# Attention loop of a fused decoder layer: scores issued two quads ahead, query heads seven ahead, exponentials before output highs, output lows one quad later

## The edit

LEAD goes from 6 to 7 and a second constant, SOON = 2, is the distance at which scores and row maxima run ahead. ScalarE takes the exponentials of quad n + 1 before the output highs of quad n - 2. VectorE takes the output lows of quad n - 3 at the head of step n, just behind the reciprocals; before, it took those of quad n - 2 behind the maximum. Additions to x now stand behind the wave's parts in VectorE's step. The absorption of a head group, and the load of its weights in later chunks, come one step earlier.

```diff
@@ -74,9 +74,10 @@
 WAVE_STARTS = (4, 18)
 MCOL = 128 + 2 * QR2 + KVLR + 2 * DR
 VCOL = KVLR + D
-LEAD = 6
-FIRST_BANKS = (4, 5, 6, 7, 4, 6)
-FIRST_FREE = (0, 0, 0, 0, 1, 3)
+LEAD = 7
+SOON = 2
+FIRST_BANKS = (4, 5, 6, 7, 4, 6, 5)
+FIRST_FREE = (0, 0, 0, 0, 1, 3, 2)
 Y_SLOTS = (2, 3)
 FCOL = 2 * KT * 128 + D
 STAGES = 2
@@ -539,9 +540,9 @@
             for n in range(NQ):
                 c, k = n // BQ, n % BQ
                 if n + LEAD < NQ:
-                    swap_halves(n + LEAD, n % 2)
+                    swap_halves(n + LEAD, (n + LEAD) % 2)
                 if c == 0:
-                    if k % BC == 2 and k // BC + 2 < NG:
+                    if k % BC == 1 and k // BC + 2 < NG:
                         grp = k // BC + 2
                         sp.wait_ge(mw_done, 2 * grp + 2)
                         if grp + 1 < NG:
@@ -720,12 +721,12 @@
                     scale_probs(n)
                 if n + LEAD - 1 < NQ:
                     take_sine(n + LEAD - 1)
-                ahead = n + 11
+                ahead = n + LEAD + 5
                 if ahead % BC == 0 and BQ <= ahead < NQ:
                     load_mw(ahead // BQ, ahead % BQ // BC)
                 if c and k % BC == 0 and n < NQ:
                     load_wo(c, k // BC)
-                if c == 0 and k % BC == 1 and k // BC + 2 < NG:
+                if c == 0 and k % BC == 0 and k // BC + 2 < NG:
                     for i in range(2 * (k // BC + 2), 2 * (k // BC + 3)):
                         rot_parts(i, i)
                 if c == NCH - 1 and k == 6:
@@ -906,7 +907,8 @@
             recurrence_constants()
             for job in range(HG, LEAD):
                 take_query(job)
-            negative_max(0)
+            for n in range(SOON):
+                negative_max(n)
 
 
             wave = Linked(dve, wave_chain)
@@ -1112,25 +1114,26 @@
                 c, k = n // BQ, n % BQ
                 if n < NQ:
                     invert_sums(n)
+                if n > 2:
+                    outputs_low(n - 3)
                 if n + LEAD < NQ:
                     take_query(n + LEAD)
-                if n + 1 < NQ:
-                    negative_max(n + 1)
+                if n + SOON < NQ:
+                    negative_max(n + SOON)
                 for w, part in wave_parts(DVE_MID_SLOTS, n):
                     dve_part(w, part)
-                if n > 1:
-                    outputs_low(n - 2)
                 if c == 0 and k % BC == 3:
                     wo_low(k // BC)
-                if c == 0 and k % BC == 1 and k // BC + 2 < NG:
+                if c == 0 and k % BC == 0 and k // BC + 2 < NG:
                     for i in range(2 * (k // BC + 2), 2 * (k // BC + 3)):
                         mw_low(i, i, bank(ABSORB_BANK)[:, 4 * KVLR * (i % 2):])
+                for w, part in wave_parts(DVE_SLOTS, n):
+                    dve_part(w, part)
                 for m in range(KT):
                     if k % BC == Y_SLOTS[m] and BC <= n < NQ:
                         add_outputs(n // BC - 1, m)
-                for w, part in wave_parts(DVE_SLOTS, n):
-                    dve_part(w, part)
-
+
+            outputs_low(NQ - 1)
             for m in range(KT):
                 add_outputs(NCH * NG - 1, m)
 
@@ -1336,17 +1339,17 @@
                     probs_out(n - 2)
                 if c == 0 and k % BC == 3:
                     wo_high(k // BC)
-                if c == 0 and k % BC == 1 and k // BC + 2 < NG:
+                if c == 0 and k % BC == 0 and k // BC + 2 < NG:
                     for i in range(2 * (k // BC + 2), 2 * (k // BC + 3)):
                         mw_high(i, bank(ABSORB_BANK)[:, 4 * KVLR * (i % 2):])
                 if c == NCH - 1 and k == 6:
                     high_piece(0)
                 for w, part in wave_parts(ACT_SLOTS, n):
                     act_part(w, part)
+                if n + 1 < NQ:
+                    exponentials(n + 1)
                 if n > 1:
                     outputs_high(n - 2)
-                if n + 1 < NQ:
-                    exponentials(n + 1)
 
             act.wait_ge(y_added, TOTAL)
 
@@ -1609,7 +1612,18 @@
             pe.wait_ge(cast_set, 1)
             for job in range(HG, LEAD):
                 queries(job)
-            scores(0)
+            for n in range(SOON):
+                scores(n)
+
+            def absorb_group(grp):
+                pe.wait_ge(raw_m_in, 16 * (grp + 1))
+                pe.wait_ge(mwl_set, 2 * grp)
+                now(pe, wol_set, grp - 2)
+                for i in range(2):
+                    absorb_queries(2 * grp + i, bank(ABSORB_BANK)[:, 4 * KVLR * i:])
+
+            pe.wait_ge(qt_set, HG + 1)
+            absorb_group(2)
 
 
             def variances(w, i):
@@ -1706,8 +1720,8 @@
                 c, k = n // BQ, n % BQ
                 if n + LEAD < NQ:
                     queries(n + LEAD)
-                if n + 1 < NQ:
-                    scores(n + 1)
+                if n + SOON < NQ:
+                    scores(n + SOON)
                 for w, part in wave_parts(PE_SLOTS, n):
                     pe_part(w, part)
                 if n == NQ + 1:
@@ -1724,13 +1738,8 @@
                     pe_part(w, part)
                 if c == 0 and k % BC == 2:
                     absorb_outputs(k // BC)
-                if c == 0 and k % BC == 0 and k // BC + 2 < NG:
-                    grp = k // BC + 2
-                    pe.wait_ge(raw_m_in, 16 * (grp + 1))
-                    pe.wait_ge(mwl_set, 2 * grp)
-                    now(pe, wol_set, grp - 2)
-                    for i in range(2):
-                        absorb_queries(2 * grp + i, bank(ABSORB_BANK)[:, 4 * KVLR * i:])
+                if c == 0 and k % BC == BC - 1 and k // BC + 3 < NG:
+                    absorb_group(k // BC + 3)
 
             for m in range(KT):
                 project_outputs(NCH * NG - 1, m)
```

## The computation

```python
q = rms_norm(hidden_states @ q_a_w, q_a_ln_w) @ q_b_w          # 32 heads of 128 + 64
ckv = hidden_states @ kv_a_w                                   # latent of 64, and 64 rotated
kv = rms_norm(c_kv, kv_a_ln_w) @ kv_b_w
q_rot, k_rot = apply_rope(q_rot, pos), apply_rope(k_rot, pos)
scores = (q_pass . k_pass + q_rot . k_rot) * scale, causal mask
p = softmax(scores); out = p @ v; x = x + out @ o_w
...
x = x + wkv(time_decay, time_first, k=layernorm(x), v=ctx)     # scan over 128 steps
x = x + experts(layernorm(x)) + sigmoid(x @ Wsg) * shared(layernorm(x))
```

## Where the time went without the edit

| | |
|---|---|
| time, median of 3 runs | 1068.12 us (1066.74 to 1068.66) |
| profiled execution | 1062.47 us, its span 1060.7 us |
| TensorE (PE) busy | 941.0 us, 89% |
| VectorE (DVE) busy | 688.8 us, 65% |
| ScalarE (ACT) busy | 497.7 us, 47% |
| GpSimd (POOL) busy | 562.0 us, 53% |
| VectorE busy in 500 to 600 us | 79.41 of 100 us |
| granted TensorE clock over the span | 0.942 of full speed |

### Its profile

One profiled execution on the slowest core, in us unless ns is written; L12 is line 12 of the kernel. 1 busy time (PEld: TensorE's weight loads), 2 busy tenths in 40 slices (PEclk: granted clock), 3 DMA queues, 4 the chain that ended last, 5 costly groups with the idle time before them and its releaser, 6 DMA issues.

```text
span 1060.7 us, 17532 instructions
## 1 busy us (share of the span) xinstructions
PE 941.0 (89%) x5345; PEld 716.8 (68%) x5345; DVE 688.8 (65%) x1428; ACT 497.7 (47%) x1691; POOL 562.0 (53%) x533
## 2 busy tenths in 40 slices
PE   5999699999998988998997899898868979979976
PEld 3668567767776766766765676675646757778876
DVE  1155656666679778769779677888736687345541
ACT  1312255555554554554554555554646544335540
POOL 1102544545556686667577577666538674314440
PEclk8987799999998999998999999999999989979998
DMA  9994156565543443352333353351203221123327
GB/s 286 267 265 147 43 153 217 182 184 176 145 123 85 115 144 86 105 159 80 95 113 98 105 169 95 107 152 46 65 23 90 65 61 54 36 71 101 117 75 238
DMA packets 79354, 130.97 MB, mean 123 GB/s; under 512 B 10624, under 2 KB 47936, under 8 KB 79264
## 3 DMA queue, kind: packets, MB, share of 16 engines
q1 hardware_dynamic: 62800, 82.76, 28.0%
q0 software_dynamic: 16464, 47.10, 14.1%
HBM read 71.98 MB, written 41.06 MB: 107 GB/s over the span
## 4 chain that ended last, share of the span: by engine, by line
PE 49%; DVE 15%; POOL 15%; issue 11%; ACT 4%; DMA 4%; SPq 0%; DVEq 0%; POOLq 0%; ACTq 0%
PE ps L1414 45%; POOL qa L642 5%; DMA qs<-qt 3%; PE ps L1532 2%; POOL p L647 2%; DVE qt L855 2%; DVE nmax L861 2%; ACT p L1263 2%; DVE qa L852 1%; DVE ps L1095 1%; POOL e2b L668 1%; DVE oTl L873 1%; PE ps L1802 1%; PE ps L1824 1%; DVE bb L964 1%
## 5 line engine op out<-in xcount | busy, mean ns | idle before, releaser
L647 POOL TENSOR_TENSOR p<-p,pinv 128x512 f32<-128x512 f32 x128 | 133.0, 1039 | 201.6 <-DVE pinv L868 201.3
L1263 ACT ACTIVATE p<-ps,nmax 128x128 f32<-128x128 f32 x512 | 180.8, 367 | 114.8 <-DVE nmax L861 112.7
L642 POOL TENSOR_TENSOR qa<-qa,qs 128x512 f32<-128x512 f32 x128 | 163.4, 1277 | 49.0 <-DMA qs<-qt 48.4
L1414 PEld LDWEIGHTS ps<-ka,qa 128*128 128x128 f32 x1024 | 139.7, 198 | 3.6
L1414 PE MATMUL ps<-ka,qa 128*128 128x128 f32 x1024 | 138.3, 279 | 0.0
L1277 ACT ACTIVATE oTh<-ps 128x256 fp32r<-128x256 f32 x128 | 49.1, 384 | 187.3 <-PE ps L1414 187.3
L1414 PE MATMUL ps<-qn1h,mw 128*128 128x512 f32 x256 | 116.5, 455 | 10.0 <-DVE mw L775 7.0
L852 DVE TENSOR_TENSOR qa<-ps,rope 128x512 f32<-128x512 f32 x128 | 87.2, 681 | 53.4 <-PE ps L1414 52.9
L1414 PE MATMUL ps<-pT,ckv 128*64 128x256 f32 x512 | 85.0, 411 | 32.1 <-ACT pT L1270 31.9
L1263 ACT ACTIVATION_READ_ACCUMULATOR p<-ps,nmax 128x1 f32 x512 | 105.0, 205 | 0.0
L1414 PE MATMUL ps<-oTh,wo 128*128 128x512 f32 x256 | 98.9, 427 | 1.7 <-DVE oTl L873 0.9
(11 more groups left out here) (231 smaller groups left out, 2010.6 us busy)
## 6 DMA issues: line engine op xcount, KB each, us to landing
mw<-mws POOLq DMA_DIRECT2D x24, 1024.0 KB, 5.5
hs<-hrow SPq DMA_DIRECT2D x64, 258.0 KB, 8.5
qs<-qt SPq DMA_DIRECT2D x256, 64.0 KB
wo<-wos POOLq DMA_DIRECT2D x24, 512.0 KB, 4.1
mws<-mw SPq DMA_DIRECT2D x8, 1024.0 KB, 8.1
raw_m<-in_head SPq DMA_DIRECT2D x8, 896.0 KB, 6.2
raw_v<-in_head SPq DMA_DIRECT2D x8, 640.0 KB, 5.8
rows<-hs SPq DMA_DIRECT2D x39, 129.0 KB, 2.1
```

The costliest lines, as they stand in the source:

```text
L642: pool.tensor_tensor(query, query, qs[:, job % 2, :], ALU.subtract).then_inc(q_set, 1)
L647: pool.tensor_tensor(p[:, n % 3, :, :], p[:, n % 3, :, :], pinv[:, n % 3, :].unsqueeze(2).to_broadcast([128, HG, S]), ALU.mult).then_inc(s ...
L1263: last = act.activation(p[:, n % 3, hd, :], bank(S_BANK + n % 2)[:, hd * S:hd * S + S], ACT.Exp, bias=nmax[:, n % 2, hd:hd + 1], accum_out ...
L1414: return pe.matmul(out, lhsT, rhs, start=start, stop=stop, **kw)
```

## Forecast, written ahead of the run

The prediction took TensorE to bound the attention loop, busy nine tenths of it, so only its waits could change. From 1068.1 us, +3 for waves, -5 for chunk 0 and +1 for the start gave 1067 us, range 1057 to 1077 us.

## On the chip

Run time went up by 3.1%.

The changed kernel takes 1097.68 us (median of 4 runs, 1095.26 to 1104.4) against 1067.43 us before (4 runs): a ratio of 1.0308, 95% interval 1.028 to 1.0335. It is 3% slower. They leave out one run in the slow state, the 1094.3 us with the output lows put back.

The account below looks back on a forecast made before the run.

Parts of the forecast that it names:

- 1068.1 + 3 - 5 + 1 us: Whole kernel: +3 us for six waves in the loop, -5 us in chunk 0, some +1 us ahead of the loop; 1067 us.
- about the same slack: Heavy steps: VectorE saves 0.93 us idle ahead of the scan, its work stays, and TensorE remains tied to it.
- The way to end slower that the prediction named: Lows hold TensorE 2 us longer per wave and paired weight loads delay swapped query halves: 1078 us; slower by over 0.2%: 0.37.
- The exchange of waits: Attention loop waves: 31.9 us of waits for copied probabilities leave the path; value matmuls wait for output lows behind wave parts.
- the wave that it followed: Stretch with VectorE's scan and products, 560.44 to 565.72: value matmuls would wait for lows at about 566, ending 1 us later.
- The term of +3 us for six waves: Waves in the loop: the one followed ends 1 us later, the lighter-placed one about even; +3 us over six.
- The terms for chunk 0 and the start: Chunk 0: about 0.8 us for each of 6 absorbed-weight waits, -5 us; start: seventh head and second maximum, some +1 us.
- The waits for inverse deviations: TensorE's waits of 10.7 us: they move with the weight loads, at no clear gain.

## Afterwards

### Why the prediction was wrong

It forecast 1067 us and no change; measured were 1097.68 us against 1067.43, 3% slower.

**The main cause: the transfer for the last head of each group of four meets the load of the next weights, and TensorE now wants it sooner.** The change issues the 1 MB load of query weights at the same moment as the transfer that swaps that head's halves for the sine part (in the group followed at the end of chunk 0, 248.51 us beside 248.49 and 249.03). The transfer then landed after 6.4 us, counted from its second issue; with the load issued 0.4 us behind it, it took 4.95 us before the change, and 2.1 us with no weight load beside it. TensorE wanted the head 4.9 us after the issue, before the change 7.1 us. So it waited up to 3.0 us at the scores, 24.4 us in total instead of 8.1, 22.8 of them in groups whose last head met the load. The granted clock fell after many of its waits, and the same 5345 matmuls took 14.5 us longer. With this load alone issued one step later the changed kernel took 1072.66 us: the ratio to the kernel before fell from 1.0308 to 1.0058. That is four fifths of the loss, from one line.

**The step that failed** was the sum, 1068.1 + 3 - 5 + 1 us: it held no term for TensorE's waits for the sine part of a query. Its only word on slack was that TensorE stays tied to VectorE "by about the same slack"; the slack to the swapped halves, which pass through a DMA and GpSimd, was not worked out. Measured, these waits grew by 16.3 us, and the load that causes most of them is worth 25.0 us of the kernel's time. In steps of the loop the transfer and the scores that need it stand two apart before and after, so a count of steps shows nothing. But the steps aren't equally long: the third and the fourth of each four hold half an output projection, 1.5 us of TensorE's time, and in chunk 0 the third holds 1.0 us of absorption too. The change moved the group's first scores from behind this work of the third step to ahead of it. The sum had no term for the clock either.

**The way to end slower that the prediction named was half right.** It gave 1078 us if two things came together: output lows that hold TensorE 2 us longer in each wave, and swapped halves delayed by "the two weight loads issued together". The halves were delayed, but not by the two loads together. With both loads in one step, behind the transfer, the kernel before took 1062.31 us, no slower (ratio 0.9974); with the two drawn apart the changed kernel still took 1093.57 us. It is the one load in front of the transfer that costs. Put there in the kernel before, where TensorE leaves 7.1 us in the group followed, it cost 12.6 us, nearly all of it idle time; in the changed kernel it costs 25.0 us, and there 15.4 us are longer matmuls.

**A load from another queue can hold the transfer up.** The Trainium skill's page "DMA: Bandwidth & Descriptors", section "Issuing engines are not separate DMA queues", says that transfers started by the scalar, sync or GpSimd engine end up on the same 16 DMA engines and interleave there. The traces agree: the swap is issued by SyncE's queue and the load by GpSimd's, and the swap's 2.1 us become 6.4.

**The exchange of waits was right in kind and too small in size.** The prediction had the waits for copied probabilities go and the value matmuls wait for output lows behind the wave's work. Measured: 31.9 us of the one became 32.4 us of the other, and 6.8 us for exponentials came on top, though scores two quads ahead were to take the exponentials off TensorE's path. In the wave that it followed TensorE waited 2.32 us for the lows where it had waited 1.73, and 2.01 us more for exponentials ahead of that; the forecast had this wave end 1 us later. The term of +3 us for six waves wasn't measured by itself. With the weight load put back the kernel is 0.6% slower, some 6 us, where the whole sum said 1 us faster. With the lows put back in their old place, all else as changed, the kernel took 1088.74 us (1075.97 to 1094.3); with the weight load put back too, 1070.01 us, the same ratio of 1.0058 as with the load alone. So once the load is out of the way the lows' place costs nothing that shows; beside it, it may cost 9 us or more.

**One reading of the profile was wrong.** The prediction said that the value matmuls at 562.00 us waited behind VectorE's scan and its products. Those lasted until 565.72, and the row maximum, at 558.48, stood ahead of them. It was done by 559.17. ScalarE's rows in the kernel before show what stood directly ahead of the exponentials, its own wave work and the output highs:

```profile
558.66 1.14 ACT L1291 ACTIVATE e<-e 128x512 f32<-128x512 f32 x2
559.70 0.36 ACT L1277 ACTIVATE oTh<-ps 128x256 fp32r<-128x256 f32 x1
559.97 0.36 ACT L1263 ACTIVATE p<-ps,nmax 128x128 f32<-128x128 f32 x1
...
561.34 0.61 ACT L1270 ACTIVATE pT<-ps 128x512 f32<-128x512 f32 x1
```

The 1.73 us wait was thus not one for VectorE's scan. That the lows would come behind the scan in the changed kernel was right all the same.

**The terms for chunk 0 and the start** were near. Waits for absorbed weights fell by 3.9 us (7.0 to 3.1) where 5 were forecast. The first value matmuls came at 134.24 us instead of 132.92, 1.3 us later where 1 was forecast. The waits for inverse deviations stayed at 10.7 us, where no clear gain was forecast.

What stays open is the last 0.6%. Scores two quads ahead and exponentials first brought no gain that any run shows: every kernel with them was slower than the one before. TensorE's waits went on to the next thing that it needs from VectorE or GpSimd: with the weight load put back it waited 41.9 us for output lows where it had waited 31.9 us for copied probabilities. Not tried alone were the additions to x behind the wave's parts, the exponentials ahead of the output highs, and the longer start.

### What to carry to other kernels

When every engine's work is shifted by one step of a software pipeline, count each dependency in microseconds and not in steps: long and short steps alternate, and a transfer that had a long step to land may now have only short ones. Place bulk loads behind the small transfers that the critical engine is about to need, or a step away from them, even when they come from another engine's queue. And when you price waits on TensorE, leave room for a lower clock after them, as a range and not as a fixed share: here the slower matmuls cost 14.5 us beside 20.1 us of added idle time, and 5.0 us beside 24.5 us in the kernel with the output weights' load two steps later.

### What the runs showed of the hardware

A pair of 64 KB transfers inside on-chip memory landed 2.1 us after its second issue with no weight load beside it, 4.95 us with a 1 MB load issued 0.4 us behind it, and 6.4 us with the load issued between its two halves and a 0.5 MB store 1 us later. The store alone, issued 0.6 us behind the pair, went with the 2.1 us. In the kernel before with the load moved 0.3 us ahead of the pair it was 5.7 us. In these cases the order of issue within a microsecond, from two different queues, was worth 0.8 to 1.5 us.

The clock fell after some of TensorE's waits and not after others like them. In the changed kernel, busy times in three stretches (columns as above):

```profile
240.00:250.00 10.00, 10.00 (x62) 7.23 (x59) 6.86 (x15) 5.81 (x23) 5.78 (x6) 1.00 0.32 87
250.00:260.00 10.00, 7.04 (x37) 4.77 (x36) 4.55 (x8) 3.82 (x18) 4.00 (x4) 0.80 0.66 190
260.00:270.00 10.00, 10.00 (x51) 7.20 (x50) 4.74 (x10) 3.81 (x13) 2.31 (x3) 0.86 0.12 23
```

In the last one TensorE is busy all 10 us and does 51 matmuls where the first has 62. The clock came back only within that stretch (value matmuls of 1.12 us at 259.08, the transposes again 0.60 at 262.82). The kernel with the output weights' load two steps later runs the same instructions in chunk 0. Its wait for the same head is 2.92 us long, and the granted clock stays at 1.00:

```profile
250.00:260.00 10.00, 7.08 (x45) 4.75 (x44) 5.63 (x11) 3.47 (x12) 3.87 (x4) 1.00 0.53 170
```

A shorter wait can bring the lower clock too: in the kernel before, the granted clock was 0.60 in 562 to 566 us, right after the wait of 1.73 us. So the length of a wait alone does not tell what it costs. The Trainium skill's page "TensorE: Matmul & The Clock Gate", in "Part 1: The HAM clock gate", says that the engine's default is the throttled state and activity releases it. The changed kernel's trace agrees, with a granted clock of 0.80 around the 2.96 us wait, 0.86 in the busy stretch behind it and 1.00 from 265 us on.
